# First hop of a graph network: the node rows of the last 848 edges come by SyncE, one transfer each

## The chip, the cores and the metric

The kernel runs on one core of one Trainium2 chip. The metric is device time in microseconds (us). Before the change three runs took 2833.55, 2836.92 and 2833.88 us, median 2833.88. The profile is of one more execution, which took 2834.92 us; its span, from the first instruction to the last, is 2833.1 us.

The engines are called as in the profile: PE (TensorE, matmuls and transposes), DVE (VectorE), ACT (ScalarE), POOL (GpSimd) and SP (SyncE). SP only waits, computes with registers and starts transfers. SPq and ACTq in a row mark an instruction of the SP or ACT queue that starts a transfer.

## The reference, cut to what matters

There are 100000 nodes with 16 features, and 50000 edges, sorted by their target node `dst`. Three message passing steps run over the same edges:

```python
h = maximum(layernorm(x), 0)
x = x + L0(h, edge_attr_16, src, dst)     # softmax over each node's edges, per channel
h = maximum(layernorm(x), 0)
# L1: two hops, each a mean of rows over the edges of a node
h1 = relu(mean_by_dst(h[src]) @ W1_l + b1 + h @ W1_r)
x = x + mean_by_dst(h1[src]) @ W2_l + b2 + h1 @ W2_r
```

The stage that the change touches is the first hop of L1: for each edge the row of its source node is fetched (`h[src]`), normalised, and averaged over the edges that share a target.

## The kernel before, in words

The program is a row of blocks, and all engines meet at the end of each: `setup`, `edge_softmax` (L0), `first_hop` and `hop_and_nodes` (the second hop and then the nodes' output). Between two blocks no engine runs ahead.

Edges are tiled in iterations of ITE = 1024, each of T = 8 tiles of 128 edges (one edge for each partition); 50000 edges make NI = 49 iterations, and the last one holds 50000 - 48 x 1024 = 848 real edges. The padding up to 50176 has source 0.

`first_hop` runs this for every iteration i:

- POOL (line 792) starts eight indirect transfers, one for each tile: 128 rows of 17 words (16 features and a position) of `f_tab`, picked by `src_t`, go to `g_all`. Four semaphores in a ring, `g_full`, count them; POOL itself waits only for the transfers of four iterations before (line 788).
- DVE waits for the eight tiles (line 873), adds `x_all` (line 876) and takes the statistics of the layernorm (helper lines 250 to 262). ACT makes the reciprocal root (lines 275 and 277), DVE writes the normalised rows to `stage_all` (line 287).
- PE turns the eight tiles (line 819) so that edges lie along the free axis. DVE runs a scan over 1024 edges (line 889) that multiplies by a flag, `keep`, at each edge: 1 while the target stays, 0 where a new one begins. PE turns the result back (line 828), DVE takes the mean (lines 894 and 896).
- SP loads the flags of the iteration after next (line 777, two buffers) and stores the means to `a_tab` (line 780).

DVE works in program order: scan and means of iteration i - 1 (lines 916 and 917), then the rows of iteration i (lines 919 and 920), and in the first 28 iterations also a count over all targets (line 922: lines 859 and 861), which says how many edges each later block of nodes needs. ACT besides issues 20 small weight loads in iteration 8 (line 803) and three in iteration 16 (line 807).

The second hop begins with POOL's gather from `a_tab` (line 1055), which may only start when all means are stored: SP waits for all 49 stores (line 781) before the block ends.

A register on SP is filled and used once in the kernel before: line 1020, in the last stage, loads one number and checks that it lies between 1 and 49 before SP waits on it.

Of the kernel before, what the change touches and what calls it, by code (L numbers as in the profile page):

```python
# [8 lines left out]
i32 = mybir.dt.int32  # L9
# [4 lines left out]
P = 128  # L14
N, E, F = 100000, 50000, 16
# [5 lines left out]
T = Q * J  # L21
# [4 lines left out]
NTL = EP // P  # L26
# [13 lines left out]
U = 2 * Q  # L40
NG = NI * U
AHEAD = 3
RW = 4
SHARE = 2 * U
RING = 4
# [8 lines left out]
def tiles_of(i):  # L54
    return slice(i * T, (i + 1) * T)


def table_rows(t, i):

    return t[0:EP, :].rearrange("(p t) f -> p t f", p=P)[:, tiles_of(i), :]  # L60


def row_slice(row, i, parts):
    one = row.rearrange("o (i e) -> (o i) e", e=ITE)[i].rearrange("(o e) -> o e", o=1)
    return one.broadcast_to([parts, ITE])


def gnn_program(nc, x, src, dst, efeat, w_msg, b_msg, w_attn, b_attn, w1l, b1, w1r, w2l, b2, w2r, out):
    keep_d = nc.dram_tensor("keep_d", (1, EP), f32).ap()
    mask_d = nc.dram_tensor("mask_d", (1, EP), f32).ap()  # L70
    f_tab = nc.dram_tensor("f_tab", (N + EP, XW), f32).ap()
    a_tab = nc.dram_tensor("a_tab", (EP + P, F), f32).ap()
    ag_tab = nc.dram_tensor("ag_tab", (N + EP, LK), f32).ap()

    with ExitStack() as ctx:
        def sb(name, shape, dt=f32):
            return ctx.enter_context(nc.sbuf_tensor(name, shape, dt))

        def sem(name):
            return ctx.enter_context(nc.semaphore(name))  # L80

        gate, pool_gate = sem("gate"), sem("pool_gate")
        ident = sb("ident", [P, P])
        ones3 = sb("ones3", [3, P], bf16)
        wts = sb("wts", [SK, CH])
        out_sum = sb("out_sum", [P, F])
        w1 = sb("w1", [P, P])
        b1c = sb("b1c", [P, 1])
        epsc = sb("epsc", [P, 1])
        w2g = sb("w2g", [P, G, F])  # L90
        w2n = sb("w2n", [P, G * F])
        b2r = sb("b2r", [3, NK * F], bf16)
        src_t = sb("src_t", [P, NTL], i32)
        row_t = sb("row_t", [P, NTL], i32)
        x_all = sb("x_all", [P, NTL, F])

        x_full = [sem(f"x_full{k}") for k in range(RING)]

        setup(nc, pool_gate, x, src, dst, keep_d, mask_d, a_tab, w_msg, b_msg, w_attn, b_attn,
              ident, wts, out_sum, epsc, src_t, row_t, x_all, x_full)  # L100
        edge_softmax(nc, gate, pool_gate, x, efeat, mask_d, f_tab, ag_tab, ident, epsc, wts, out_sum, src_t, row_t, x_all, x_full)
        with ExitStack() as hops:
            def hsb(name, shape, dt=f32):
                return hops.enter_context(nc.sbuf_tensor(name, shape, dt))

            g_all = hsb("g_all", [P, NTL, XW])
            stage_all = hsb("stage_all", [P, NTL, LK])
            ag_all = hsb("ag_all", [P, NTL, LK])
            rc_all = hsb("rc_all", [P, NTL])
            need = hsb("need", [1, NT], i32)  # L110
            first_hop(nc, gate, pool_gate, dst, w1l, b1, w1r, w2l, b2, w2r, ones3, w1, b1c, w2g, w2n, b2r, f_tab, a_tab, keep_d, ident, epsc, src_t, need, x_all, g_all, stage_all, ag_all, rc_all)
            hop_and_nodes(nc, gate, pool_gate, x, f_tab, a_tab, ag_tab, keep_d, out, ident, epsc, ones3, w1, b1c, w2g, w2n, b2r,
                          row_t, need, x_all, g_all, stage_all, ag_all, rc_all)

# [157 lines left out]
def layernorm_rstd(nc, act, s, n, epsc, vs, ln, rs):  # L272

    act.wait_ge(s["sqsum"], n)
    nc.scalar.activation(ln, vs, ACT.Ln, bias=epsc[:, :], scale=1.0 / F).then_inc(s["ln"], 1)  # L275
    act.wait_ge(s["ln"], n)
    nc.scalar.activation(rs, ln, ACT.Exp, scale=-0.5).then_inc(s["rstd"], 1)
# [439 lines left out]
                        difference(g)  # L717


def first_hop(nc, gate, pool_gate, dst, w1l, b1, w1r, w2l, b2, w2r, ones3, w1, b1c, w2g, w2n, b2r, f_tab, a_tab, keep_d, ident, epsc, src_t, need, x_all, g_all, stage_all, ag_all, rc_all):  # L720
    ctx = ExitStack()
    with ctx:
        def sb(name, shape, dt=f32):
            return ctx.enter_context(nc.sbuf_tensor(name, shape, dt))

        def sem(name):
            return ctx.enter_context(nc.semaphore(name))
# [4 lines left out]
        cc, sq = (sb(f"h1_{n}", [P, T, F]) for n in ("cc", "sq"))  # L732
        acc = sb("h1_acc", [EK, 2, ITE])
        dstn = sb("h1_dst", [NC, CHUNK], i32)
        until = sb("h1_until", [NC, NT], i32)
        under = sb("h1_under", [NC, CHUNK])
        counts = sb("h1_counts", [NC, NT])
# [4 lines left out]
        p_b = ctx.enter_context(nc.psum_tensor("h1_pb", [P, CHUNK], f32))[:, 0:T * EK].rearrange("p (t k) -> p t k", k=EK)  # L742

        g_full = [sem(f"h1_g_full{k}") for k in range(RING)]
        keep_full = [sem(f"h1_keep_full{k}") for k in range(2)]
        ls = layernorm_sems(sem, "h1")
        cleared, x1_done, tr_done, acc_done, bk_done, rc_done, mean_done, stored = (
# [18 lines left out]
        with nc.Block() as block:  # L766
            @block.sync
            def _(sp):
                full = E // CHUNK
                sp.wait_ge(cleared, 3)  # L770
                sp.dma_start(dstn[0:full, :], dst[0:full * CHUNK].rearrange("(c e) -> c e", e=CHUNK)).then_inc(d_loaded, 16)
                sp.dma_start(dstn[full:NC, 0:E - full * CHUNK], dst[full * CHUNK:E].rearrange("(c e) -> c e", c=1)).then_inc(d_loaded, 16)
                for i in range(NI + 1):
                    if i < NI:
                        if i >= 2:
                            sp.wait_ge(acc_done, i - 1)
                        sp.dma_start(keep_b[:, i % 2, :], row_slice(keep_d, i, EK)).then_inc(keep_full[i % 2], 16)
                    if i >= 1:
                        sp.wait_ge(mean_done, i)
                        sp.dma_start(table_rows(a_tab, i - 1), ag_all[:, tiles_of(i - 1), 0:F]).then_inc(stored, 16)  # L780
                sp.wait_ge(stored, 16 * NI)

            @block.gpsimd
            def _(pool):
                nc.gpsimd.iota(until[:, 0:LEAD], [[P * NK, LEAD]], base=P * NK, channel_multiplier=0).then_inc(ends_set, 1)
                for i in range(NI):
                    if i >= RING:
                        pool.wait_ge(g_full[i % RING], 16 * T * (i // RING))
                    pool.sem_inc(pool_gate, 1)
                    for t in range(T):  # L790
                        k = i * T + t
                        pool.indirect_dma_start(g_all[:, k, :], None, f_tab[0:N, :], bass.IndirectOffsetOnAxis(ap=src_t[:, k:k + 1], axis=0)) \  # L792
                            .then_inc(g_full[i % RING], 16)

            @block.scalar
            def _(act):
                act.dma_start(b2f[:, :].rearrange("o (k f) -> o k f", f=F), b2.rearrange("(o k f) -> o k f", o=1, k=1).broadcast_to([1, NK, F])).then_inc(b2_loaded, 16)
                for i in range(NI):
                    layernorm_rstd(nc, act, ls, i + 1, epsc, vs[:, :], lnv[:, :], rs[:, :])
                    if i == 8:  # L800
                        act.wait_ge(w_cleared, 1)
                        for to, frm in layer_weights():
                            act.dma_start(to, frm).then_inc(l_loaded, 16)
                    if i == 16:
                        act.wait_ge(v_b2, 3)
                        for k in range(3):
                            act.dma_start(b2r[k:k + 1, :], b2p[:, k, :]).then_inc(stacked, 16)
                act.wait_ge(l_loaded, 16 * 5 * G)
                act.wait_ge(stacked, 16 * 3)

            @block.tensor
            def _(pe):
# [28 lines left out]

            @block.vector
            def _(dve):
                nc.vector.memset(acc[:, :, :], 0.0).then_inc(cleared, 1)
                nc.vector.memset(stage_all[:, :, F:EK], 1.0).then_inc(cleared, 1)
                nc.vector.memset(dstn[:, :], N).then_inc(cleared, 1)
# [23 lines left out]
                    nc.vector.tensor_scalar(need[:, :], number[:, :], 1, None, ALU.max).then_inc(bounded, 1)  # L870

                def norm(i):
                    dve.wait_ge(g_full[i % RING], 16 * T * (i // RING + 1))
                    if i > 0:
                        dve.wait_ge(ls["cent"], i)
                    nc.vector.tensor_tensor(x1[:, :, :], g_all[:, tiles_of(i), 0:F], x_all[:, tiles_of(i), :], ALU.add).then_inc(x1_done, 1)
                    dve.wait_ge(x1_done, i + 1)
                    if i > 0:
                        dve.wait_ge(ls["h"], i)
                    layernorm_stats(nc, dve, ls, i + 1, x1[:, :, :], sm[:, :], cc[:, :, :], sq[:, :, :], vs[:, :])  # L880
# [382 lines left out]
```

## Time and profile before

| what | value |
|---|---|
| median of three runs | 2833.88 us |
| profiled execution | 2834.92 us, span 2833.1 us |
| busy share of the span | POOL 75%, PE 65%, DVE 62%, ACT 35% |
| first hop in the span | about 1279 to 1793 us |
| POOL's gathers of the first hop | 392, the first starts at 1280.0, the last at 1779.0 us |

How to read it: a row of grouped instructions names the line, the engine, the operation, what it writes and reads, the count, and behind the bar the busy time in us and the mean of one in ns; then the idle time just ahead of these instructions and what ended most of it. In a timeline each row has its start and its length in us. "issue" is time in which an engine waited for nothing that the profile shows. An engine's busy share over the whole span mixes stages with different limits, so the first hop is read by itself.

### The profile page before, as it was taken

What the parts mean: (1) busy time and instruction counts of PE and PEld (TensorE: products, weight loads), DVE (VectorE), ACT (ScalarE), POOL (GpSimd) and SP (SyncE); (2) the same over time, 40 slices, a digit from 0 to 9 for tenths busy, and PEclk for the clock granted to TensorE, in tenths of its full rate; (3) what the DMA queues carried; (4) which work ended last, traced back from release to release, by engine and by line L of the source; (5) the groups of instructions that cost most, each with busy time, mean ns of one, the idle gap of its engine ahead of it and who ended that gap; (6) DMA issues with size and microseconds to landing.
All of it is one profiled execution on the core that took longest, in us unless ns stands there. A gap on an engine that the chain in (4) does not pass through costs nothing. (4 is left out here: it accounts for less than half of the span.)

```text
span 2833.1 us, 24253 instructions
## 1 busy us (share of the span) xinstructions
PE 1845.1 (65%) x6020; PEld 1036.2 (37%) x6020; DVE 1762.6 (62%) x2485; ACT 1003.9 (35%) x2124; POOL 2130.2 (75%) x2141
## 2 busy tenths in 40 slices
PE   4999999999999999962222222466656634434344
PEld 1554554555455455541111121233333323222222
DVE  5999999999999999975555444222222222222222
ACT  3667676766767676640000000000000001111111
POOL 6788888888888888657777777677777777777773
PEclk9999999999999999999999999855565555555555
DMA  5321111111111111101111112100101012222221
GB/s 181 95 79 49 32 31 31 31 31 31 24 31 31 31 31 31 29 4 20 21 20 20 21 21 21 30 14 13 14 13 14 14 35 77 70 88 77 72 74 47
DMA packets 194026, 113.25 MB, mean 40 GB/s; under 512 B 137893, under 2 KB 171562, under 8 KB 192866
## 3 DMA queue, kind: packets, MB, share of 16 engines
q1 hardware_dynamic: 130078, 91.68, 11.8%
q0 software_dynamic: 62720, 19.79, 6.3%
q8 instruction: 52, 0.85, 0.1%
q14 instruction: 84, 0.69, 0.1%
q10 hardware_dynamic: 1092, 0.24, 0.0%
HBM read 72.02 MB, written 39.52 MB: 39 GB/s over the span
## 5 line engine op out<-in xcount | busy, mean ns | idle before, releaser
L1068 POOL DMA_INDIRECT ag_tab<-ag_all,row_t x392 | 387.4, 988 | 119.5 <-issue 118.3
L792 POOL DMA_INDIRECT g_all<-f_tab,src_t x392 | 380.7, 971 | 119.8 <-issue 119.8
L1055 POOL DMA_INDIRECT stage_all<-a_tab,g_all x392 | 369.9, 944 | 133.6 <-issue 119.2
L413 POOL DMA_INDIRECT f_tab<-f_all,row_t x392 | 391.8, 1000 | 96.1 <-issue 92.8
L398 POOL DMA_INDIRECT x_all<-in_x,src_t x384 | 370.5, 965 | 120.2 <-issue 100.9
L550 PE MATMUL p_e<-rows,wts 17*128 17x512 f32 x392 | 402.9, 1129 | 31.7 <-ACT al L474 31.7
L545 PE MATMUL p_hb<-rows,wts 16*128 16x512 f32 x392 | 404.4, 1133 | 9.6 <-issue 3.1
L554 PE MATMUL p_wm<-rows,wts 17*128 17x512 f32 x392 | 401.4, 1125 | 2.4 <-DVE e L612 2.4
L565 PEld LDWEIGHTS p_f<-out_sum,ratio 128*128 128x128 f32 x1568 | 341.8, 330 | 152.4 <-issue 152.4
L565 PE MATMUL p_f<-out_sum,ratio 128*128 128x16 f32 x1568 | 352.2, 375 | 7.9 <-ACT f_all L493 7.9
L1205 DVE TENSOR_TENSOR_SCAN h_acc<-h_keep,h_acc,h_two 16x1024 f32<-16x1024 f32 x49 | 114.3, 2334 | 318.9 <-PE h_two L1138 318.9
L819 PE MATMUL h_pt<-ident,stage_all 128*17 128x128 f32 x392 | 91.5, 412 | 261.5 <-DVE stage_all L287 261.5
L422 POOL TENSOR_TENSOR ratio<-n,rec 128x512 f32<-128x512 f32 x171 | 217.6, 1273 | 46.0 <-DVE n L656 38.6
L627 DVE TENSOR_TENSOR_SCAN w<-p_e,w,mask_b 128x512 f32<-128x512 f32 x196 | 249.1, 1271 | 0.1
L642 DVE TENSOR_TENSOR_SCAN s<-al,s,p_p 128x512 f32<-128x512 f32 x196 | 247.9, 1265 | 0.0
L656 DVE TENSOR_TENSOR_SCAN n<-al,n,p_p 128x512 f32<-128x512 f32 x196 | 244.9, 1250 | 0.1
L473 ACT ACTIVATE p_p<-p_e 128x512 f32<-128x512 f32 x196 | 114.1, 582 | 290.0 <-DVE p_e L633 290.0
L1164 PE MATMUL h_two<-ident,n_stage 128*128 128x128 f32 x196 | 48.3, 424 | 257.3 <-issue 232.6
L1138 PE MATMUL h_two<-h_hid,w2g 128*16 128x128 f32 x784 | 170.7, 410 | 32.2 <-ACT h_hid L1089 32.2
L275 ACT ACTIVATE h_lnv<-h_vs,epsc 128x8 f32<-128x8 f32 x49 | 14.7, 300 | 495.8 <-DVE h_vs L262 495.8
L1085 ACT ACTIVATE h_rows<-h_four 128x256 f32<-128x256 f32 x49 | 18.8, 383 | 394.8 <-PE h_four L1126 386.6
L550 PEld LDWEIGHTS p_e<-rows,wts 17*128 17x128 f32 x392 | 97.4, 307 | 162.8 <-issue 162.8
(129 smaller groups left out, 3183.0 us busy)
## 6 DMA issues: line engine op xcount, KB each, us to landing
mask_b<-mask_d SPq DMA_DIRECT2D x49, 512.0 KB, 3.8
ag_tab<-zeros SPq DMA_DIRECT2D x8, 1568.0 KB, 8.0
x_all<-ag_tab SPq DMA_DIRECT2D x23, 512.0 KB, 4.2
f_tab<-none_rows SPq DMA_DIRECT2D x8, 833.0 KB
x_all<-in_x,src_t POOLq DMA_INDIRECT x392, 2.4
f_tab<-f_all,row_t POOLq DMA_INDIRECT x392, 2.2
g_all<-f_tab,src_t POOLq DMA_INDIRECT x392, 2.4
stage_all<-a_tab,g_all POOLq DMA_INDIRECT x392, 2.4
```

What stands on the lines that cost most here:

```text
L398: pool.indirect_dma_start(x_all[:, k, :], None, x, bass.IndirectOffsetOnAxis(ap=src_t[:, k:k + 1], axis=0)) \
L413: pool.indirect_dma_start(f_tab, bass.IndirectOffsetOnAxis(ap=row_t[:, k:k + 1], axis=0), f_all[:, k, :], None) \
L545: nc.tensor.matmul(p_hb[:, :], wts[H0:SK, cols], rows[H0:SK, i % 2, q, :], start=True, stop=True).then_inc(hb_ready, 1)
L550: nc.tensor.matmul(p_e[:, g % 2, :], wts[0:EK, cols], rows[0:EK, i % 2, q, :], start=True, stop=True).then_inc(wa_ready, 1)
L554: nc.tensor.matmul(p_wm[:, :], wts[M0:M0 + EK, cols], rows[M0:M0 + EK, i % 2, q, :], start=True, stop=True).then_inc(wm_ready, 1)
L565: last = nc.tensor.matmul(p_f[:, to:to + F], ratio[:, 2 * q + half, j * P:(j + 1) * P], out_sum[:, :], start=(half == 0), stop=(half == 1))
L627: nc.vector.tensor_tensor_scan(w[:, half, to + 1:to + CHUNK + 1], p_e[:, g % 2, :], mask_b[:, i % 2, lo:lo + CHUNK], w[:, half, to:to + 1] ...
L642: nc.vector.tensor_tensor_scan(s[:, g % U, :], al[:, g % 2, :], p_p[:, g % 2, :], s[:, (g + 2) % U, CHUNK - 1:CHUNK], ALU.mult, ALU.add) \
L656: nc.vector.tensor_tensor_scan(n[:, g % U, :], al[:, g % 2, :], p_p[:, g % 2, :], n[:, (g + 2) % U, CHUNK - 1:CHUNK], ALU.mult, ALU.add) \
L792: pool.indirect_dma_start(g_all[:, k, :], None, f_tab[0:N, :], bass.IndirectOffsetOnAxis(ap=src_t[:, k:k + 1], axis=0)) \
L1055: pool.indirect_dma_start(stage_all[:, k, F:LK], None, a_tab, bass.IndirectOffsetOnAxis(ap=g_all[:, k, F:XW].bitcast(i32), axis=0)) \
L1068: pool.indirect_dma_start(ag_tab, bass.IndirectOffsetOnAxis(ap=row_t[:, k:k + 1], axis=0), ag_all[:, k, :], None) \
```

## The change

SP drops the flag loads and the stores of means. It loads the source numbers of the last 848 edges into one partition, takes them sixteen at a time into registers, and starts one transfer per edge, whose source row in `f_tab` is given by the register. POOL gathers 48 iterations instead of 49. DVE waits, in the last iteration, for all 848 rows, and clears the last two tiles of `g_all` at the start, since the padding is fetched no more. ACT gets the flag loads and the stores of means, each behind its own layernorm of that iteration, and the last wait for the stores.

```diff
+LAST = (NI - 1) * ITE
+EDGES_SP = E - LAST
+BATCH = 16
@@ first_hop @@
+        src_r = sb("h1_src", [1, EDGES_SP], i32)
+        s_loaded, rows_full = sem("h1_s_loaded"), sem("h1_rows_full")
@@ sync @@
-                for i in range(NI + 1):
-                    if i < NI:
-                        if i >= 2:
-                            sp.wait_ge(acc_done, i - 1)
-                        sp.dma_start(keep_b[:, i % 2, :], row_slice(keep_d, i, EK)).then_inc(keep_full[i % 2], 16)
-                    if i >= 1:
-                        sp.wait_ge(mean_done, i)
-                        sp.dma_start(table_rows(a_tab, i - 1), ag_all[:, tiles_of(i - 1), 0:F]).then_inc(stored, 16)
-                sp.wait_ge(stored, 16 * NI)
+                sp.dma_start(src_r[:, :], src[LAST:E].rearrange("(o e) -> o e", o=1)).then_inc(s_loaded, 16)
+                sp.wait_ge(s_loaded, 16)
+                numbers = [sp.alloc_register(f"source{k}") for k in range(BATCH)]
+
+                def gather_rows(first, many):
+
+                    for e in range(first, first + many):
+                        if e % BATCH == 0:
+                            sp.load(numbers, src_r[0:1, e:e + BATCH])
+                        row = sp.snap(numbers[e % BATCH], min_val=0, max_val=N - 1)
+                        t, p = LAST // P + e // P, e % P
+                        sp.dma_start(g_all[p:p + 1, t, :], f_tab[bass.ds(row, 1), :]).then_inc(rows_full, 16)
+
+                gather_rows(0, EDGES_SP)
@@ gpsimd @@
-                for i in range(NI):
+                for i in range(NI - 1):
@@ scalar @@
+                def load_keep(i):
+                    if i >= 2:
+                        act.wait_ge(acc_done, i - 1)
+                    act.dma_start(keep_b[:, i % 2, :], row_slice(keep_d, i, EK)).then_inc(keep_full[i % 2], 16)
+
+                def store_means(i):
+                    act.wait_ge(mean_done, i + 1)
+                    act.dma_start(table_rows(a_tab, i), ag_all[:, tiles_of(i), 0:F]).then_inc(stored, 16)
+
+                act.wait_ge(cleared, 4)
                 for i in range(NI):
+                    if i < 2:
+                        load_keep(i)
                     layernorm_rstd(nc, act, ls, i + 1, epsc, vs[:, :], lnv[:, :], rs[:, :])
+                    if i >= 1:
+                        store_means(i - 1)
+                        if i + 1 < NI:
+                            load_keep(i + 1)
...
+                store_means(NI - 1)
+                act.wait_ge(stored, 16 * NI)
@@ vector @@
+                nc.vector.memset(g_all[:, E // P:NTL, :], 0.0)
@@ norm(i) @@
-                    dve.wait_ge(g_full[i % RING], 16 * T * (i // RING + 1))
+                    if i < NI - 1:
+                        dve.wait_ge(g_full[i % RING], 16 * T * (i // RING + 1))
+                    else:
+                        dve.wait_ge(rows_full, 16 * EDGES_SP)
```

## Rows read from the trace of the kernel before

**Rows 1.** Groups of instructions in the first hop, 1279 to 1795 us.
```profile
L792 POOL DMA_INDIRECT g_all<-f_tab,src_t x392 | 380.7, 971 | 119.8 <-issue 119.8
L275 ACT ACTIVATE h_lnv<-h_vs,epsc 128x8 f32<-128x8 f32 x49 | 14.7, 300 | 495.8 <-DVE h_vs L262 495.8
```

**Rows 2.** Waits in the first hop: in total, times, longest.
```profile
DVE h_x L876 <- DMA g_all<-f_tab,src_t: 83.9, 47, 11.0
POOL g_all L792 <- issue: 119.8, 392, 0.6
```

**Rows 3.** Timeline of the end of the first hop, all engines.
```profile
1771.32 0.29 DVE L876 TENSOR_TENSOR h_x<-g_all,x_all 128x128 f32<-128x128 f32 x1 [1.30 <-DMA g_all<-f_tab,src_t]
...
1778.97 0.95 POOL L792 DMA_INDIRECT g_all<-f_tab,src_t  x1 [0.30 <-issue]
...
1779.80 0.29 DVE L896 TENSOR_TENSOR ag_all<-h_pb,rc_all 128x128 f32<-128x128 f32 x1
1780.12 11.18 SPq L780 DMA_DIRECT2D a_tab<-ag_all  x2
1782.31 0.29 DVE L876 TENSOR_TENSOR h_x<-g_all,x_all 128x128 f32<-128x128 f32 x1 [2.21 <-DMA g_all<-f_tab,src_t]
...
1790.60 0.29 DVE L896 TENSOR_TENSOR ag_all<-h_pb,rc_all 128x128 f32<-128x128 f32 x1
...
1794.30 0.94 POOL L1055 DMA_INDIRECT stage_all<-a_tab,g_all  x1 [14.38 <-POOLq L766]
```

**Rows 4.** Timeline of the SP queue in the first microseconds of the program.
```profile
1.43 0.33 SPq L152 DMA_DIRECT2D srcn<-in_src  x1
...
2.98 0.27 SPq L156 DMA_DIRECT2D wts<-in_L_gnn_b_attn  x1
3.29 0.32 SPq L157 DMA_DIRECT2D wts<-in_L_gnn_W_msg  x1
3.65 0.27 SPq L158 DMA_DIRECT2D wts<-in_L_gnn_b_msg  x1
```

**Rows 5.** The transfers of line 803 in ACT's queue: duration min/median/max, first and last start.
```profile
L803 ACTq DMA_DIRECT2D b1c<-in_L_gnn_b x4: 441/442/457, 1376.7 to 1383.8; - x4
```

**Rows 6.** Line 1020, one register on SP, and line 1021, the transfer behind it.
```profile
L1020 SPq TENSOR_LOAD <-need x27: 263/269/491, 2295.6 to 2813.7; - x27
L1020 SPq FUSED_REGOPS  x27: 147/147/186, 2296.1 to 2814.0; - x27
L1020 SPq SEQ_ASSERT  x27: 18/18/37, 2296.3 to 2814.2; - x27
...
L1021 SPq DMA_DIRECT2D x_all<-ag_tab x28: 246/320/526, 2315.5 to 2815.1; - x28
```

**Rows 7.** Line 218 of setup, which waits for the first transfers of rows 4.
```profile
L218 DVE CAST srcf<-srcn x1: 427/427/427, 11.7 to 11.7; 98x512 f32<-98x512 int32 x1
...
  DMA srcn<-in_src: 8.7, 1
```

**Rows 8.** Timeline of the start of the first hop, SP and DVE.
```profile
1281.75 0.39 DVE L845 MEMSET stage_all<- 128x392 f32 x1 [0.28 <-issue]
...
1282.68 0.24 SPq L771 DMA_DIRECT2D h_dst<-in_dst  x1
...
1283.83 2.12 SPq L777 DMA_DIRECT2D h_keep<-keep_d  x2
1293.74 0.29 DVE L876 TENSOR_TENSOR h_x<-g_all,x_all 128x128 f32<-128x128 f32 x1 [11.04 <-DMA g_all<-f_tab,src_t]
```

**Rows 9.** Transfers of the SP queue: KB each, median us from issue to landing.
```profile
h_keep<-keep_d SPq DMA_DIRECT2D x49, 68.0 KB
...
h_keep<-keep_d SPq DMA_DIRECT2D x49, 64.0 KB, 2.0
srcn<-in_src SPq DMA_DIRECT2D x1, 194.0 KB
h_dst<-in_dst SPq DMA_DIRECT2D x1, 194.0 KB
```

More of the change, by code:

```diff
@@ L42 @@
 AHEAD = 3
+LAST = (NI - 1) * ITE
+EDGES_SP = E - LAST
+BATCH = 16
+assert EDGES_SP % BATCH == 0
 RW = 4
@@ L110, in gnn_program @@
             need = hsb("need", [1, NT], i32)
-            first_hop(nc, gate, pool_gate, dst, w1l, b1, w1r, w2l, b2, w2r, ones3, w1, b1c, w2g, w2n, b2r, f_tab, a_tab, keep_d, ident, epsc, src_t, need, x_all, g_all, stage_all, ag_all, rc_all)
+            first_hop(nc, gate, pool_gate, src, dst, w1l, b1, w1r, w2l, b2, w2r, ones3, w1, b1c, w2g, w2n, b2r, f_tab, a_tab, keep_d, ident, epsc, src_t, need, x_all, g_all, stage_all, ag_all, rc_all)
             hop_and_nodes(nc, gate, pool_gate, x, f_tab, a_tab, ag_tab, keep_d, out, ident, epsc, ones3, w1, b1c, w2g, w2n, b2r,
@@ L717, in _, with first_hop @@
                         difference(g)
-def first_hop(nc, gate, pool_gate, dst, w1l, b1, w1r, w2l, b2, w2r, ones3, w1, b1c, w2g, w2n, b2r, f_tab, a_tab, keep_d, ident, epsc, src_t, need, x_all, g_all, stage_all, ag_all, rc_all):
+def first_hop(nc, gate, pool_gate, src, dst, w1l, b1, w1r, w2l, b2, w2r, ones3, w1, b1c, w2g, w2n, b2r, f_tab, a_tab, keep_d, ident, epsc, src_t, need, x_all, g_all, stage_all, ag_all, rc_all):
     ctx = ExitStack()
```

## The prediction

> **What bounds the kernel now.** I read the grouped instructions of the first hop first. POOL starts 392 gathers there, 971 ns each with 306 ns (119.8 / 392) in front of each, and that idle time is "issue" throughout: POOL waits for nobody [rows 1, 2]. One iteration of eight gathers so costs 8 x 1.277 = 10.2 us, and 49 of them make the hop. The waits show the other side: DVE waits 47 times for gathered rows, 83.9 us in all and 11.0 of them before the first rows, so some 1.6 us in each later iteration [rows 2]. DVE is nearly as long as POOL.
>
> How nearly is seen in the timeline of the hop's end. DVE adds the rows of iteration 47 at 1771.32; by 1779.80 + 0.29 = 1780.09 it has written the means of iteration 46 and stands ready for the rows of iteration 48, which arrive at 1782.31, 2.21 us later [rows 3]. DVE's own loop is thus 8.8 us, with its waits for PE and ACT inside. From that last add it is 8.6 us to the end of the last means (1790.60 + 0.29), and the second hop's first gather starts at 1794.30, after POOL has idled 14.38 us [rows 3]. So the end of the hop hangs on one instant, the add of iteration 48, and everything behind it is a fixed tail of 12 us.
>
> **What the change takes away.** Eight gathers go from POOL, 10.2 us. They are worth less than that. The rows of iteration 47 still come when they did, and DVE, in order, must write the means of 46 before it can add iteration 48. If the rows of 48 are there, that add moves from 1782.31 to about 1780.1: 2.2 us is all that there is to win, since DVE's loop is late next. POOL only idles longer in front of the second hop.
>
> **What it adds on SP.** The add of 48 now also waits for 848 transfers, and SP makes them one after the other. I cost one edge from rows.
>
> The transfer itself: one contiguous run into one partition. The nearest are the two 1 KB bias loads into one partition, 0.27 us each, with 0.04 us to the next instruction (2.98 + 0.27 to 3.29) [rows 4]: 0.31 us. Below: 0.246 + 0.04 = 0.29, the shortest of line 1021 [rows 6]. Above: 20 transfers in one go on ACT took 442 ns each [rows 5], 0.48 with the same gap. I take 0.31, the shape being the nearest.
>
> A row address that comes from a register has no transfer like it before. It can cost nothing (then 0), and the dearest register work on SP is a FUSED_REGOPS of 147 ns [rows 6]; I take 0.06 more on the transfer, nearer to nothing because both are single instructions.
>
> Turning the number into an address: one FUSED_REGOPS, 147 ns, from 2814.0 to the next start at 2814.2, so 0.19 us with its gap [rows 6]. It could be folded away (0). It could also carry a check like that of line 1020, 18 ns and a gap of 0.05 [rows 6], to 0.25; I take 0.19, as nothing waits on the value.
>
> Loading sixteen numbers: the one-register load takes 269 ns [rows 6]. At the low end the batch costs the same 0.27, 0.02 per edge; at the high end sixteen times that, 4.3 us, 0.27 per edge. The sixteen lie side by side in one partition and come with one instruction, so I stay near the low end: 0.06.
>
> Together 0.31 + 0.06 + 0.19 + 0.06 = 0.62 us per edge, 848 x 0.62 = 526 us. The ends are 0.29 + 0.02 = 0.31 (263 us) and 0.48 + 0.15 + 0.25 + 0.27 = 1.15 (975 us).
>
> When does SP begin? Its source numbers come behind the load of `dst`, 194 KB in 97 rows, issued at 1282.68 [rows 8, 9]. The load of the same shape in setup, issued at 1.43, let DVE go at 11.7 [rows 4, 7]: 10.3 us, so the earliest is 1293. The first two flag loads, 136 KB [rows 9], now leave from ACT at that same time instead of behind it. By 194 KB in 10.3 us they could add up to 7 us; I take 4, a start at 1297. That they were held up before is seen in 2.12 us for two issues [rows 8].
>
> The loop ends at 1297 + 526 = 1823, the last row lands some 2.0 us later, like a flag load [rows 9], and DVE adds iteration 48 at 1825 instead of 1782.3: **+42.5 us**. The tail behind is the old one: ACT, done with all else, stores the last means as SP did.
>
> For the hop not to grow, the loop has to end by 1780.3, so one edge may cost (1780.3 - 1297) / 848 = 0.570 us; for +5.7 us, 0.577. My 0.62 is over by 0.05, well inside what I do not know: a free address alone would undo it. But the four terms have more room above (0.53) than below (0.31).
>
> **What is moved to ACT.** 98 transfers, two per iteration at up to 0.44 us each [rows 5], 0.9 us against 10 us of idle time per iteration (495.8 / 49) [rows 1]. Queued behind them is the next layernorm's root, which is due only in the next iteration. A store now goes after the root of the next iteration, some 3.5 us later, but nothing reads `a_tab` in this hop. The flags for iteration i + 1 are issued once scan i - 1 has passed, as before, more than an iteration ahead of their scan with a landing of 2.0 us [rows 9]. Without that cover a late flag load would push a scan, and with it DVE's loop, by its delay once; I cost this at 0. ACT's new first wait ends with DVE's first clears, long before its first root, which stands behind the add at 1293.74 [rows 8]. DVE's extra clear is shorter than the 0.39 us one of line 845 and lies in the 11.04 us that DVE waits for its first rows [rows 8]: 0.
>
> **The sum.** The profiled execution took 2834.92 us (span 2833.1, 1.8 around it). 2834.92 + 42.5 = 2877.4, and the median of the runs lies 1.0 below that execution: 2876.4, put at 2877 us.
>
> **The rivals.** *SP is in time (not slower).* If the register arithmetic and the address cost a little less, for instance 0.10 and 0.02 instead of 0.19 and 0.06, an edge costs 0.49 and the loop ends at 1297 + 416 = 1713, hidden behind POOL. Then the add stands at 1780.1 and the time is 2833.88 - 2.2 = 2831.7. The point from which it decides is 0.577 us per edge; for it speak the short bias loads [rows 4], against it that the register work of line 1020 is 0.19 already without any transfer [rows 6]. Chance 0.35.
>
> *The loads go number by number.* If a load of sixteen registers takes sixteen times the 269 ns [rows 6], an edge costs 0.31 + 0.06 + 0.19 + 0.27 = 0.83, the loop ends at 1297 + 704 = 2001, the add comes at 2003, +221 us, 3055 us. For it: the row of one register is nearly as long as a whole transfer, so its time is not set by what it carries. Against it: one instruction for one contiguous run. Chance 0.12.
> The Trainium skill speaks for this rival: "Runtime: NRT & Kernel Launch", section "Instruction fetch mechanics", gives register loads about 200 ns per register even in bulk. By that figure, an estimate, sixteen would take 3.2 us, an edge 0.76 and the kernel about 2996. The trace agrees for one register (269 ns) and shows none with several.
>
> *It gets clearly faster.* This would need DVE to begin iteration 48 more than 5.7 us earlier, and its loop of 8.8 us in program order allows 2.2 [rows 3]. Only something unseen could do that: 0.03.
>
> **How the numbers follow.** Forecast, SP late by 0.577 to 0.78 us per edge: 0.50; its own range is 2840 to 3000 (0.58 to 0.765 per edge). In time: 0.35. Number by number: 0.12. Clearly faster: 0.03. A range from 2830 to 3000 takes in the forecast but its last slice (0.02) and the case in time; the number-by-number case and the clearly faster one stay out, so 0.17 is left out. A change of under 0.2%, 5.7 us, can't be told from none here. Slower by more: 0.50 + 0.12 = 0.62; within: 0.35; faster by more: 0.03.
>
> **What would show it.** SP's rows in the first hop: a transfer per edge near 0.33 us, one FUSED_REGOPS of about 0.15 us, and 53 loads near 1 us; the sum per edge against 0.57. The first of them should start near 1297. Right is: DVE's last add waits for transfers of SP, some 40 us beyond 1782, with POOL idle since about 1770. If that add stands at 1780 and waits for nothing, SP was in time and I am wrong; if the loads show 4 us, the second rival holds. Wrong in another way would be a scan that waits for flags, or a root that waits behind ACT's transfers.

## The result and the profile after

Over nine runs of each kernel the change takes 2825.89 us at the median, against 2834.78 us before; the ratio is 0.9972, with a 95% interval from 0.9963 to 0.9981. By the ratio that is some 8 us faster, and the interval leaves out 1. The forecast was 2877 us, in a range from 2830 to 3000. The profiled execution took 2824.59 us, its span is 2822.8 us.

In the kernel after, line 803 holds POOL's gathers (792 before), 889 and 891 the count (859, 861), 909 the add of the gathered rows (876), 929 the means (896), 1088 the second hop's gather (1055), and 787 to 790 SP's loads and rows.

SP first. The rows are its instructions by line: duration in ns as minimum, median and maximum, then the first and the last start.

```profile
L787 SPq TENSOR_LOAD <-h_src x53: 1190/1230/1756, 1296.0 to 1719.6; - x53
...
L788 SPq FUSED_REGOPS  x848: 44/44/64, 1297.3 to 1727.1; - x170
...
L790 SPq MOVE g_all<-f_tab x848: 29/29/42, 1297.4 to 1727.2; - x170
L790 SPq DMA_DIRECT2D g_all<-f_tab x848: 224/225/386, 1297.4 to 1727.2; - x170
```

SP starts its rows at 1297.4, where the prediction put the start, and issues the last at 1727.2. That is (1727.2 - 1297.4) / 847 = 0.507 us per edge, under the 0.577 from which SP would have decided. SP is in time by some 45 us.

The end of the hop, in the timeline, answers to [rows 3] (start, length; in brackets the idle time before, and what ended it):

```profile
1764.90 0.29 DVE L909 TENSOR_TENSOR h_x<-g_all,x_all 128x128 f32<-128x128 f32 x1 [1.55 <-DMA g_all<-f_tab,src_t]
...
1773.38 0.29 DVE L929 TENSOR_TENSOR ag_all<-h_pb,rc_all 128x128 f32<-128x128 f32 x1
1773.59 0.28 DVE L909 TENSOR_TENSOR h_x<-g_all,x_all 128x128 f32<-128x128 f32 x1
...
1781.88 0.29 DVE L929 TENSOR_TENSOR ag_all<-h_pb,rc_all 128x128 f32<-128x128 f32 x1
...
1785.72 0.94 POOL L1088 DMA_INDIRECT stage_all<-a_tab,g_all  x1 [22.36 <-POOLq L772]
```

The add of iteration 48, at 1773.59, waits for nothing and follows the means of 46 directly. It stands 8.69 us behind the add of 47; before it was 10.99 (1771.32 to 1782.31, [rows 3]). So the last iteration gives 2.3 us, the gain that the prediction allowed. But the add of iteration 47, in which no row of SP has a part, comes at 1764.90 instead of 1771.32, 6.4 us earlier. That is the greater part of the gain, and the prediction had nothing for it.

The groups of the first hop show where it is from (count, busy us, mean ns, then idle time before):

```profile
L803 POOL DMA_INDIRECT g_all<-f_tab,src_t x384 | 366.6, 955 | 117.5 <-issue 117.5
```

A gather takes 955 ns at the mean instead of 971 [rows 1]; over 384 gathers that is 16 x 384 = 6.1 us. The pause in front of each is still 306 ns.

### The profile page after: what moved, and what is told of

It reads as the page before. It is cut to its first block and busy times, and to the rows that moved or that the text cites. A ratio compares the mean times of both kernels' runs of the same rounds, so it can differ in the third digit from the quotient of the medians.

```text
span 2822.8 us, 26844 instructions
## 1 busy us (share of the span) xinstructions
PE 1839.2 (65%) x6020; PEld 1033.3 (37%) x6020; DVE 1762.5 (62%) x2486; ACT 1003.9 (36%) x2124; POOL 2115.3 (75%) x2133
## 5 line engine op out<-in xcount | busy, mean ns | idle before, releaser
L803 POOL DMA_INDIRECT g_all<-f_tab,src_t x384 | 366.6, 955 | 117.5 <-issue 117.5
L291 DVE SCALAR_TENSOR_TENSOR n_stage<-n_cc,n_rs 128x512 f32<-128x512 f32 (+2 forms) x28 | 17.6, 628 | 223.7 <-ACT n_rs L281 223.7
```

## Which gathers became faster

The gather of the second hop takes 0.94 us [rows 3], and so do most of the first hop, in both kernels. What exceeds 944 ns I call the stretch of a gather. It can be summed from the group's row: before 380.7 - 392 x 0.944 = 10.7 us, after 366.6 - 384 x 0.944 = 4.1 us. The timeline of before, POOL and DVE alone, shows which gathers are stretched:

```profile
1386.65 0.68 DVE L859 TENSOR_TENSOR h_under<-h_dst,h_until 98x512 f32<-98x512 int32 x1
...
1386.91 1.24 POOL L792 DMA_INDIRECT g_all<-f_tab,src_t  x1 [0.30 <-issue]
...
1388.46 0.94 POOL L792 DMA_INDIRECT g_all<-f_tab,src_t  x1 [0.30 <-issue]
...
1397.20 0.94 POOL L792 DMA_INDIRECT g_all<-f_tab,src_t  x1 [0.31 <-issue]
1397.21 0.71 DVE L859 TENSOR_TENSOR h_under<-h_dst,h_until 98x512 f32<-98x512 int32 x1
```

A gather that starts 0.26 us behind the count's compare takes 1.24 us; one that starts 0.01 us ahead of it takes 0.94. Over the 28 compares of the hop the stretched gather ends 1.50 us behind the compare's start, wherever it began (offset 0.07: 1.43 us; 0.26: 1.24), which is 0.82 us behind the compare's end. One that starts more than 0.56 us behind it is not stretched by it. By the starts in the trace, 25 of the 28 compares of before have such a gather on them, 10 of the 28 after.

The count is not alone in this. Of the 10.7 us of before, 8.5 lie on the 25 gathers behind the compare, and 1.9 on 27 gathers that start 0.06 to 0.15 us behind the add of line 876, whose two inputs lie in SBUF too. They end 0.82 us behind the add's end, as this one behind the add at 1771.32 [rows 3]:

```profile
1771.39 1.04 POOL L792 DMA_INDIRECT g_all<-f_tab,src_t  x1 [0.30 <-issue]
```

A long DVE instruction is not enough. The scan has one of its long inputs, `h_pt`, in PSUM:

```profile
L889 DVE TENSOR_TENSOR_SCAN h_acc<-h_keep,h_acc,h_pt 17x1024 f32<-17x1024 f32 x49 | 114.3, 2334 | 62.3 <-PE h_pt L819 62.3
```

By the starts in the trace 92 gathers begin under a scan of before, at least 0.15 us ahead of its end, and none of them takes more than 0.95 us. In the kernel after, 2.7 of the 4.1 us lie behind the compare. So 5.8 of the 6.6 us that the change takes off the stretch are the count's.

The Trainium skill has a rule for this place: "SBUF — State Buffer", section "Who interferes with whom", says that a VectorE instruction with two inputs in SBUF contends with a GpSimd instruction that reads SBUF, since its second input comes through a read port that the two engines share; its section "SBUF: two separate sides" says that whoever comes first keeps it for the whole instruction. The trace agrees where the compare is first (1.24 us against 0.94). Where the gather is first it does not: the compare at 1397.21 takes 0.71 us against 0.68, and doesn't wait for the gather's end at 1398.14.

Why fewer of them after? The count runs at a fixed place in DVE's program behind the add, and the add follows the landing of the gathered rows. The trace gives the median time from a gather's issue to its landing; here in the kernel before and then after:

```profile
g_all<-f_tab,src_t POOLq DMA_INDIRECT x392, 2.4
```

```profile
g_all<-f_tab,src_t POOLq DMA_INDIRECT x384, 3.2
```

Before, the landing is steady. DVE so runs at a fixed distance behind POOL, and that distance puts the compare right ahead of a gather's start in nearly every iteration. After, SP's single rows travel beside the gathers, the add follows the last gather's start by 2.4 to 5.2 us, and the compare falls now here and now there; a stretch needs a start in about 0.5 us out of the 1.25 from one gather to the next. This was the theory (A) that the experiments tried. Rivals were that the flag loads and stores on another queue make POOL faster (B), that eight gathers fewer made the gain, and chance.

## The experiments

Each hop's length below runs from its first gather to the first gather of the second hop, and "sum" is 514.3 us (before), plus the difference in stretch, less 2.3 us where POOL makes 384 gathers.

| kernel | gathers, busy us, mean ns | stretch us | hop us | sum us | ratio, 95% |
|---|---|---|---|---|---|
| before | 392, 380.7, 971 | 10.7 | 514.3 | | |
| after | 384, 366.6, 955 | 4.1 | 505.7 | 505.4 | 0.9972 [0.9963, 0.9981] |
| e1_act_only | 392, 379.9, 969 | 9.9 | 513.5 | 513.5 | 0.9997 [0.9988, 1.0006] |
| e2_rows_unused | 392, 375.2, 957 | 5.2 | 508.7 | 508.8 | 0.9978 [0.9969, 0.9987] |
| e3_count_late | 392, 374.1, 954 | 4.1 | 507.4 | 507.7 | 0.9970 [0.9958, 0.9982] |
| e4_count_one_input | 392, 372.4, 950 | 2.4 | 505.7 | 506.0 | 0.9970 [0.9961, 0.9980] |
| e5_no_last | 384, 374.3, 975 | 11.8 | 513.1 | 513.1 | 0.9991 [0.9982, 1.0000] |
| e6_fixed_rows | 384, 367.1, 956 | 4.6 | 506.2 | 505.9 | 0.9969 [0.9956, 0.9982] |
| e8_two_floats | 392, 380.9, 972 | 10.9 | 514.3 | 514.5 | 0.9993 [0.9984, 1.0003] |
| e9_one_float | 392, 374.5, 955 | 4.5 | 507.9 | 508.1 | 0.9972 [0.9962, 0.9982] |
| x_after_one | 384, 363.2, 946 | 0.7 | 502.3 | 502.0 | 0.9954 [0.9940, 0.9967] |

The sum meets every hop within 0.3 us. So what these kernels gain in the hop is made of two things: the gathers' stretch, and the 2.3 us at the end. Stretch and hop are from one profiled execution of each kernel; every interval of the ratio holds the hop's difference.

**e1_act_only: the move to ACT alone.**

```diff
 # the kernel before, but
-  SP: flag loads and stores of means
+  ACT: load_keep(i), store_means(i), as in the kernel after
```

> The kernel before with one part of the change: ACT issues the flag loads and the stores of means, in the order of the change; SP only loads the targets, POOL gathers all 49 iterations. Theory A (SP's single rows delay the gathers' landing, which shifts DVE against POOL, so that fewer gathers fall on the count's compare): nothing moves, gathers of the first hop stay at a mean of 971 ns, DVE's add follows the iteration's last gather by about 2.4 us, time within 2 us of before. Theory B (it is the flag loads and stores leaving at another time that speeds POOL up): the mean falls to about 955 ns and the time by about 6 us. Theory C (chance of that profile): mean anywhere between, time as before.

Measured: 2834.01 us, ratio 0.9997. The gathers:

```profile
L783 POOL DMA_INDIRECT g_all<-f_tab,src_t x392 | 379.9, 969 | 119.9 <-issue 119.9
```

At 969 ns they are nearly as long as before. Rival B falls, and the move to ACT costs nothing that these runs show.

**e2_rows_unused: SP's rows without their use.**

```diff
 # the kernel after, but
-  for i in range(NI - 1):            # POOL's gathers
+  for i in range(NI):
-  sp.dma_start(g_all[p:p + 1, t, :], f_tab[bass.ds(row, 1), :])
+  sp.dma_start(spare[p:p + 1, t - LAST // P, :], f_tab[bass.ds(row, 1), :])
...
+  # DVE waits for POOL's tiles in the last iteration too; SP waits for its rows at the end
```

> The changed kernel, but POOL gathers all 49 iterations again and SP's 848 rows go into a spare tile that nobody reads; no work is taken from POOL. Theory A: the add follows the last gather by about 3.2 us while SP is at it, the gathers fall to a mean of about 955 ns, and the kernel is some 6 us faster than before though it does more. Theory B: the same as the kernel in which only ACT's part is changed. Theory C, or if only the eight gathers taken away count: no faster than before (within 2 us), perhaps slower by the contention.

Measured: 2829.22 us, ratio 0.9978. POOL makes all 392 gathers, SP fetches 848 rows that nobody reads, and the kernel is still faster than before:

```profile
L805 POOL DMA_INDIRECT g_all<-f_tab,src_t x392 | 375.2, 957 | 119.9 <-issue 119.9
```

The stretch fell by 5.5 us and the hop by 5.6. So the mere traffic of the rows gives most of the gain; that POOL is spared eight gathers is not needed for it.

**e5_no_last: eight gathers spared, without the rows.**

```diff
 # the kernel before, but
-  for i in range(NI):                # POOL's gathers
+  for i in range(NI - 1):
+  nc.vector.memset(g_all[:, (NI - 1) * T:NTL, :], 0.0)
```

> The kernel before, but the 1024 rows of iteration 48 are fetched by nobody: the tiles are cleared at the start and POOL makes 384 gathers (so the means of the last targets are computed from zeros). Flags and stores stay on SP. This is the change with its rows at no price and no traffic. Theory A (the single rows' traffic shifts DVE against POOL, and that spares the gathers the count's compare): without that traffic the gathers stay at 968 to 972 ns, DVE's add follows the last gather's start by 2.4 us, and only the 2.2 us go that DVE's loop allows: ratio 0.9992, some 2832.7 us. Rival (taking eight gathers from POOL is what gained the 8 us): ratio 0.9972, some 2827 us.

Measured: 2831.88 us, ratio 0.9991.

```profile
L792 POOL DMA_INDIRECT g_all<-f_tab,src_t x384 | 374.3, 975 | 117.3 <-issue 117.3
```

and the end of its hop in the timeline:

```profile
1780.92 0.29 DVE L898 TENSOR_TENSOR ag_all<-h_pb,rc_all 128x128 f32<-128x128 f32 x1
1781.13 0.28 DVE L878 TENSOR_TENSOR h_x<-g_all,x_all 128x128 f32<-128x128 f32 x1
```

The last add again follows the means of 46 directly, and the hop loses those 2.3 us, of which a longer stretch (11.8) takes 1.1 back. Rows at no price are worth less than the rows that SP fetches: the rival falls.

**e3_count_late: the count at another place.**

```diff
 # the kernel before, but
   for t in range(T):
       last = nc.tensor.transpose(p_t[...], stage_all[...], ident[:, :])
+      if t == 1:
+          last.then_inc(tr_part, 1)
...
+  dve.wait_ge(tr_part, b + 1)
   nc.vector.tensor_tensor(under[:, :], dstn[:, :], until[...], ALU.is_lt)
```

> The kernel before, but DVE's count waits until PE has turned two of the iteration's eight tiles, so its compare starts some 0.6 us later against POOL's gathers; it still ends before the scan may start. Theory A (a gather that starts in the first 0.56 us of the compare ends only 1.50 us after the compare's start): the next gather now starts about 0.85 us after the compare, no gather lasts over 1.1 us, the mean falls from 971 to about 950 ns, and the time falls by about 8 us. If the phase does not matter: 971 ns and no change.

Measured: 2824.95 us, ratio 0.9970. The timeline of one iteration:

```profile
1374.92 0.94 POOL L793 DMA_INDIRECT g_all<-f_tab,src_t  x1 [0.30 <-issue]
...
1375.77 0.69 DVE L863 TENSOR_TENSOR h_under<-h_dst,h_until 98x512 f32<-98x512 int32 x1 [0.84 <-PE h_pt L820]
1376.16 1.11 POOL L793 DMA_INDIRECT g_all<-f_tab,src_t  x1 [0.30 <-issue]
```

DVE now idles 0.84 us ahead of each count, and the kernel is 8 us faster, since the compare mostly starts inside a running gather and the next gather starts 0.58 us or more behind it. The iteration shown is one of the 8 that are still met, for a shorter time: 1.11 us. No gather was expected to last over 1.1 us; the longest lasts 1.20, and the mean is 954 ns, not 950.

**e4_count_one_input: the same place, another compare.**

```diff
 # the kernel before, but
-  nc.vector.tensor_tensor(under[:, :], dstn[:, :], until[...].broadcast_to([NC, CHUNK]), ALU.is_lt)
-  nc.vector.tensor_reduce(counts[:, b:b + 1], under[:, :], AX.X, ALU.add)
+  # dstf: dstn as float32, converted once
+  nc.vector.tensor_scalar(under[:, :], dstf[:, :], float(...), None, ALU.is_lt, ALU.add,
+                          accum_out=counts[:, b:b + 1])
```

> The kernel before, but the count is one DVE instruction that compares with a constant and sums as it goes (one operand in SBUF instead of two), on targets turned to float once. Theory A, in the form that it is the compare's second operand which holds POOL up: no gather of the first hop is stretched to 1.2 us or more, mean about 950 ns, 8 us faster than before. If any long DVE instruction at that place holds POOL up, gathers of 1.1 us and more stay and the gain is under 4 us.

Measured: 2825.43 us, ratio 0.9970. The compare stands where it stood, and the gather behind it at the same distance:

```profile
1373.75 0.68 DVE L862 TENSOR_SCALAR_CACHE_REDUCE h_under<-h_dstf 98x512 f32<-98x512 f32 x1
1374.01 0.94 POOL L793 DMA_INDIRECT g_all<-f_tab,src_t  x1 [0.30 <-issue]
```

Offset 0.26, length 0.68 us, as at 1386.65 in the kernel before; but the gather takes 0.94 us, not 1.24. In 23 of the 28 iterations a gather starts in the part that was stretched before, and none of these is longer than 947 ns. So it is not enough that DVE works at that time; it takes this instruction.

**e8_two_floats and e9_one_float: what it is in the instruction.**

```diff
 # e8: the kernel before, but
+  nc.vector.tensor_copy(dstf[:, :], dstn[:, :]); nc.vector.tensor_copy(untilf[:, :], until[:, :])   # once
+  nc.vector.tensor_tensor(under[:, :], dstf[:, :], untilf[...].broadcast_to([NC, CHUNK]), ALU.is_lt)
 # e9: the kernel before, but
+  nc.vector.tensor_copy(dstf[:, :], dstn[:, :])                                                     # once
+  nc.vector.tensor_scalar(under[:, :], dstf[:, :], float(...), None, ALU.is_lt)
```

> The kernel before, whose count still compares two tiles in SBUF, but as float32 copies instead of int32 (two conversions in the first iteration). Theory A with the second input as the cause: the gathers that start 0.05 to 0.56 us behind the compare are still stretched to 1230 to 1440 ns, the mean stays at 968 to 973 ns, the ratio at 1.000. Rival (the integers are the cause, as the compare has to convert them): the stretched gathers go, mean about 950 ns, ratio 0.997.

> The kernel before, whose count compares the float32 copy with a constant (one tile in SBUF as input) and still sums in a second instruction. Theory A with the second input as the cause: no gather is stretched behind the compare, mean 948 to 954 ns, the hop 7 to 8 us shorter, ratio 0.997. Rival (e4_count_one_input gained because its sum was folded in and DVE's count became one instruction shorter): the gathers stay near 970 ns and the ratio at 1.000.

Measured: e8 2832.36 us, ratio 0.9993; e9 2826.06 us, ratio 0.9972. In e8 nothing is changed for the gathers, so the integers are not the cause:

```profile
1386.15 0.69 DVE L866 TENSOR_TENSOR h_under<-h_dstf,h_untilf 98x512 f32<-98x512 f32 x1
1386.22 1.43 POOL L795 DMA_INDIRECT g_all<-f_tab,src_t  x1 [0.30 <-issue]
```

e9 met its ratio; but its mean, 955 ns, is just over the range, its hop 6.4 us shorter and not 7 to 8, and no gather was to be stretched:

```profile
1354.59 0.42 DVE L864 TENSOR_SCALAR h_under<-h_dstf 98x512 f32<-98x512 f32 x1
1354.65 1.17 POOL L794 DMA_INDIRECT g_all<-f_tab,src_t  x1 [0.30 <-issue]
...
1395.39 0.94 POOL L794 DMA_INDIRECT g_all<-f_tab,src_t  x1 [0.30 <-issue]
1395.93 0.65 DVE L864 TENSOR_SCALAR h_under<-h_dstf 98x512 f32<-98x512 f32 x1
```

With one input the gather is still held back, to 1.17 us at an offset of 0.06: it ends 1.23 us behind the compare's start, again 0.82 behind its end. The stretch is smaller only because this compare takes 0.42 us instead of 0.68. And it works the other way too: a compare that comes 0.54 us after a gather's start takes 0.65 us. Held off until the gather's end at 1396.33, this compare would have ended at 1396.75; it ends at 1396.58. So a compare of two tiles collides with a gather, and this fast compare of one tile does too; the compare of e4, of one tile, with the sum folded in and in 0.68 us, doesn't. Whether it is the sum or the slower pace that spares the gathers in e4, these runs don't separate.

The Trainium skill's "SBUF — State Buffer", section "Who interferes with whom", says that a tensor_scalar can take both ports, and so contend, unless it is the form that writes out its accumulator. The trace agrees: 1.17 us beside the plain form (e9), 0.94 beside the accumulating one (e4).

**e6_fixed_rows and e7_one_by_one: what a row costs SP.**

```diff
 # e6: the kernel after, but
-  sp.load(numbers, ...) ; row = sp.snap(...)
-  sp.dma_start(g_all[p:p + 1, t, :], f_tab[bass.ds(row, 1), :])
+  sp.dma_start(g_all[p:p + 1, t, :], f_tab[113 * e:113 * e + 1, :])
 # e7: the kernel after, but
-BATCH = 16
+BATCH = 1
```

> The kernel after, but SP's transfers take their row from a constant (row 113 x e) instead of the source number, so no register is loaded or turned into an address (the rows fetched are others than the reference's). What the prediction mis-sized: if a register in the address costs the transfer nothing, the transfer still shows 225 ns and the pitch falls from 0.416 us within a batch to about 0.28 us, 848 of them in some 240 us, over at 1535; if the register does cost on the transfer, the transfer falls under 0.2 us. The time: theory A says that traffic in the first 240 us still covers 24 of the 28 iterations with a count, so the gathers stay near 955 ns and the ratio near 0.997; if the gain came only from SP's rows being spread over the whole hop, it falls to 0.9985.

> The kernel after, with one number per register load instead of sixteen: 848 loads instead of 53. By the trace of before one such load takes 269 ns, with gaps some 0.45 us, and an edge 0.416 + 0.45 = 0.87 us, 848 of them 735 us: SP ends at 2032, the last add stands at 2034, 250 us later than in the kernel before: about 3085 us. This is the late SP of the prediction: if its mechanism holds, the kernel is longer by what SP is late, us for us, with the tail of 12 us behind it. If a load costs the same 1.23 us for one number as for sixteen, an edge takes 1.65 + 0.42 = 2.07 us and the kernel ends near 4100 us; if the loads run beside the transfers, SP is in time and the kernel stays at 2826 us.

Measured: e6 2823.95 us, ratio 0.9969; e7 3195.03 us in one run. SP's rows in e6:

```profile
L786 SPq DMA_DIRECT2D g_all<-f_tab x848: 214/252/660, 1295.8 to 1555.6; - x170
```

A row at a fixed address costs (1555.6 - 1295.8) / 847 = 0.307 us, where 0.28 was expected. In the kernel after the starts inside a batch are 0.428 us apart in the mean (0.416 at the median): the register and its arithmetic add 0.121. The transfer itself is not longer with a register in its address (225 ns against 252). What is left to 0.507 is the load's share, 0.08. As theory A said, the gain stays though SP is done after half the hop, because the counts are all in its first 28 iterations (the hop falls by 8.1 us).

In e7 the loads and the transfers, by line, and then the end of the hop in the timeline:

```profile
L787 SPq TENSOR_LOAD <-h_src x848: 476/496/947, 1296.4 to 2141.4; - x170
...
L790 SPq DMA_DIRECT2D g_all<-f_tab x848: 259/260/289, 1297.1 to 2142.0; - x170
```

```profile
2143.19 0.29 DVE L909 TENSOR_TENSOR h_x<-g_all,x_all 128x128 f32<-128x128 f32 x1 [362.96 <-DMA g_all<-f_tab]
...
2155.32 0.94 POOL L1088 DMA_INDIRECT stage_all<-a_tab,g_all  x1 [385.42 <-POOLq L772]
```

An edge costs 0.998 us, not the 0.87 expected, as a load of one number takes 496 ns here and not the 269 of [rows 6]; why, stays open. Its mechanism is that of the forecast, and it holds: the last add moves from 1782.31 to 2143.19, by 360.9 us, and the kernel is 360 us longer; the second hop follows 12.1 us behind. Sixteen numbers in one load take 1.23 us, so a number more adds (1230 - 496) / 15 = 49 ns.
The 200 ns per register that the Trainium skill's "Runtime: NRT & Kernel Launch", section "Instruction fetch mechanics", gives also for loads in bulk are not what this trace shows.

These two kernels also show how much traffic it takes. The landing of the gathers, in e6 and then in e7:

```profile
g_all<-f_tab,src_t POOLq DMA_INDIRECT x384, 3.3
```

```profile
g_all<-f_tab,src_t POOLq DMA_INDIRECT x384, 2.5
```

With one row per us (e7) the gathers land as before, in 2.5 us, and their mean is 971 ns again. With two per us (after) and three (e6) they land later and the collisions scatter. What in the rows holds the gathers back was not separated.

**x_after_one: both together.** The kernel after, with the count of e4.

> The kernel after together with the one-input count of e4_count_one_input. Theory A: the gathers' excess goes altogether (mean 945 to 950 ns), and the 2.3 us of the shorter end come on top of what e4 alone gained: ratio 0.9962, some 2824 us, 2 us under the kernel after. If the two gains are of separate origin (the change's own 8 us are not the compare's), they add up: 0.9972 x 0.9970 = 0.9942, some 2818 us.

Measured: 2820.62 us, ratio 0.9954. The interval holds both expected ratios, so the trace has to decide:

```profile
L804 POOL DMA_INDIRECT g_all<-f_tab,src_t x384 | 363.2, 946 | 117.4 <-issue 117.4
```

The stretch is gone but for 0.7 us, and the hop is 12.0 us shorter: 10.0 of stretch and 2.3 at the end. e4 alone still had 2.4 us of stretch, 2.1 of them on 27 gathers behind the add; here the add meets 3 gathers, for 0.3 us. So the rows' traffic spares these too. Two gains of separate origin would have made 8.6 + 8.6. By the ratio the kernel is 13 us under before, where the change alone is 8 under it; the intervals of the two ratios just overlap, and that this kernel is faster than the one after rests on the hop, 502.3 us against 505.7.

## Why the prediction was wrong, step by step

Two steps failed. The register work of an edge was put at 0.25 us and cost 0.12, and with that SP is in time. And POOL's pace, which the prediction kept as it was, changed and gave the greater part of the gain.

- **SP's start** (1297): the first load at 1296.0, the first row at 1297.4. Right, though 4 us of it were a choice between 0 and 7.
- **The transfer** (0.31 us): 0.307 at a fixed address. Right.
- **Register in the address, and turning the number into it** (0.06 + 0.19): 0.121 together. This is the mis-sized term of the sum: with 0.121 in place of 0.25 it makes 0.49. It was taken from the 147 ns FUSED_REGOPS of [rows 6]; the one here takes 44 ns, with a MOVE of 29. The prediction had 0 as the low end of both and judged them by the nearest row by name.
- **The loads' share** (0.06): 0.08. A little low, and nearer to the low end of 0.02 than to the 0.27 of the rival "number by number", which falls.
- **The sum per edge** (0.62): 0.507, under the stated break-even of 0.577. With that the +42.5 us fall. The rival "SP is in time", with 0.49 per edge and an end at 1713, described SP nearly as it came out.
- **The last row's landing** (2.0 us): in e7 the last transfer starts at 2142.0 and the add at 2143.19, so 1.2. Too long, and it decides nothing.
- **What an SP in time gains** (2.2 us, as DVE's loop is late next): 2.3 at this place, in the kernel after and in e5. Right, but not the whole of it, so that this rival's 2831.7 us missed as well.
- **POOL's pace** (971 + 306 ns per gather, kept through the change): the step that failed without a term in the sum. The 971 ns were a mean over plain gathers of 944 and stretched ones of up to 1437, and the stretch hung mostly on where DVE's count fell. The 2.2 us were counted from an add of iteration 47 that stays where it was; it moved by 6.4, and the add of 48 by 8.7. "Only something unseen could do that" had a chance of 0.03; yet 392 x (971 - 944) = 10.6 us could have been worked out from [rows 1] and the 0.94 of [rows 3], and the pairs of compare and stretched gather stood in the timeline of before. A rival "the gathers' distance to DVE changes, and with it their length" would have been worth between +1 us (e5) and -10 us (x_after_one).
- **ACT's moved transfers** (0): e1 shows 0.9997, from 0.9988 to 1.0006. Right, as far as these runs can tell.

## What to carry to other kernels

Before you take a mean duration as fixed, compare it with the shortest instructions of its group, and look up what runs on the other engines when the long ones start: the difference times the count is a gain or a loss that any shift of phase can bring. A gain that comes from such a shift is not the edit's own; find the two instructions that collide and change one of them, as e4 did in one line and for the same 8 us. And don't price a register operation by another row of its name: a FUSED_REGOPS took 147 ns at line 1020 of the kernel before [rows 6] and 44 ns here.

## What had not been expected of the hardware

- An indirect gather that starts 0.05 to 0.56 us behind the start of a 98x512 compare of two tiles takes up to 1.45 us instead of 0.94; it ends 0.82 us behind the compare. Behind a 128x128 add of two tiles in 0.29 us it takes up to 1.07 and ends at the same 0.82; under a scan of 2.33 us with one input in PSUM it isn't held back. With a compare of one tile and a constant in 0.42 us it ends at the same 0.82 behind it; with the accumulating form in 0.68 us it isn't held back.
- Traffic of two single rows of 17 words per us delays the landing of 128-row gathers from 2.4 to 3.2 us at the median; one row per us does not.
- Waiting can pay: with 23.5 us of new idle time ahead of the count, the kernel of e3 is 8 us faster.

```profile
L863 DVE TENSOR_TENSOR h_under<-h_dst,h_until 98x512 f32<-98x512 int32 x28 | 19.4, 694 | 23.5 <-PE h_pt L820 23.5
```
